# Moving one scan direction's preparation into the scan loop, with a third decay tile and an eleventh slot for expert weights

## What was changed

Of the second direction's preparation only its u projections and conv taps stay ahead of the loop. Its x projection, its dt and both directions' remaining z projections become nine "lazy" products in banks 6 and 7, issued by TensorE ahead of the loop (two) and in units 3 to 13. ScalarE does the Silu, Abs, Relu, Exp, Ln and copies of these in the loop, with table loads in units 1, 11 and 21, and GpSimd does their seven additions, subtractions and products over 864 columns (six new ones after units 7 to 12 and one that moves from unit 4 to 13) and the small splitting operations (units 5 and 6). The first direction's softplus has its last subtraction on VectorE instead of GpSimd, and Ln starts after 1+e. Decay tiles go from two to three, made two units ahead. All three runs of placeholder transposes on TensorE (40, 30 and 4) around the start of the loop are gone. Routing tiles and three tiles of the expert stage share memory with other buffers, which gives room for an eleventh slot and puts the extra half slot (first weights only) outside the mixer's memory, so that it is loaded before the loop; the eleventh slot's second half is loaded after the routed tokens are made, and the loads of the expert stage are issued pair by pair.

```diff
 HALF = W // 2
-C_ROWS = 3
+C_ROWS, DECAYS, FLOWS = 3, 3, 4
 NS, DR = 16, 12
...
-EARLY, MIDDLE, LATE = 7, 1, 2
...
-SKIP_UNITS = (8, 10, 12, 14)
...
+PRELUDE = ([("u", d, c) for d in range(2) for c in range(CH)] + [("z", 0, 0), ("xd", 0, 0)] + [("dt", 0, c) for c in range(CH)])
+READERS = {"u": "v", "z": "a", "xd": "v", "dt": "av"}
+LAZY = ([("z", 0, 1), ("z", 0, 2), ("xd", 1, 0)] + [("dt", 1, c) for c in range(CH)] + [("z", 1, c) for c in range(CH)])
+LAZY_BANK = 6
+PE_LAZY = {3: (2,), 5: (3, 4), 6: (5,), 12: (6, 7), 13: (8,)}
+SKIP_UNITS = {8: (0, 0), 10: (0, 1), NS + 4: (1, 0), NS + 6: (1, 1)}
...
-                sp.wait_ge(made, len(PRELUDE))
+                load_w1(sp, mem, w, SLOTS, loaded)
+                sp.wait_ge(lazy_made, len(LAZY))
...
-                pe.wait_ge(act_freed, freed(job("z", 1, CH - 1), "a"))
-                hold_clock(nc, mem, job_bank("z", 1, CH - 1), 40)
-                pe.wait_ge(act_freed, freed(job("z", 1, 1), "a"))
-                pe.wait_ge(ve_freed, freed(job("z", 1, 1), "v"))
+                for c in range(2):
+                    pe.wait_ge(act_freed, freed(job("dt", 0, c), "a"))
+                    pe.wait_ge(ve_freed, freed(job("dt", 0, c), "v"))
+                    project_lazy(c)
                 spread_b(0)
                 spread_c(0)
-                hold_clock(nc, mem, job_bank("z", 1, CH - 1), 30)
                 for u in range(UNITS):
                     if u + 1 < UNITS:
                         spread_b(u + 1)
+                        spread_c(u + 1)
+                    for k in PE_LAZY.get(u, ()):
+                        project_lazy(k)
...
                         add_y(u - 1)
                     if u in SKIP_UNITS:
-                        add_skip(*divmod(SKIP_UNITS.index(u), 2))
-                    if u == 5:
-                        hold_clock(nc, mem, Y_BANK[1], 4)
+                        add_skip(*SKIP_UNITS[u])
...
                 act.preload_act_table(ACT.Exp)
+                for c in range(CH):
+                    size(c)
                 exp_sizes(0)
-                exp_sizes(1)
-                nc.scalar.activation(mem.dt[1], mem.dt[1], ACT.Relu).then_inc(rest_made, 1)
-                for d in range(2):
-                    log_sizes(d)
+                act.preload_act_table(ACT.Ln)
+                log_sizes(0)
+                act.preload_act_table(ACT.Exp)
                 decay(0)
+                decay(1)
                 for u in range(UNITS):
-                    if u < UNITS - 1:
-                        decay(u + 1)
                     keep_c(u)
-                    if 6 <= u < 6 + 2 * CH:
-                        skip(*divmod(u - 6, CH))
+                    if u + 2 < UNITS:
+                        decay(u + 2)
+                    if u == 1:
+                        for c in range(CH):
+                            silu_channel(1, c)
+                        silu_gate(0, 1)
+                        silu_gate(0, 2)
+                        act.preload_act_table(ACT.Exp)
+                    if 2 <= u < 2 + CH:
+                        skip(0, u - 2)
+                    if u == 4:
+                        keep_xd(1)
+                    if u == 6:
+                        size_and_rest(0)
+                        size_and_rest(1)
+                    if u == 7:
+                        size_and_rest(2)
+                        exp_sizes(1)
+                    if u == 11:
+                        act.preload_act_table(ACT.Ln)
+                        log_sizes(1)
+                        act.preload_act_table(ACT.Exp)
+                    if u == 13:
+                        keep_z(0)
+                        keep_z(1)
+                    if u == 14:
+                        keep_z(2)
+                    if NS <= u < NS + CH:
+                        skip(1, u - NS)
+                    if u == NS + 5:
+                        silu_kept()
+                        act.preload_act_table(ACT.Exp)
                 act.preload_act_table(ACT.Sqrt)
             @block.gpsimd
             def _(pool):
+                chain = Tally(split_chain)
+                mid, low = slice(BC, 2 * BC), slice(2 * BC, SPLIT)
                 def z(u):
                     pool.wait_ge(scanned, u + 1)
+                    if NS - DECAYS <= u < NS:
+                        nc.gpsimd.memset(images(mem.decay[u % DECAYS])[:, :, M - 1:M], 0.0).then_inc(zeroed, 1)
                     pool.wait_ge(c_kept, u + 1)
-                    nc.gpsimd.tensor_tensor(chunks(mem.flow[u % 4]), chunks(mem.flow[u % 4]),
+                    nc.gpsimd.tensor_tensor(chunks(mem.flow[u % FLOWS]), chunks(mem.flow[u % FLOWS]),
                                             mem.c_row[u % C_ROWS].unsqueeze(1).broadcast_to([128, CH, T]), ALU.mult).then_inc(z_made, 1)
-                for k in range(2):
+                def lower_parts(d):
+                    chain.settle(pool, nc.gpsimd.tensor_copy(mem.split[d][mid], mem.xd[d][mid]))
+                    chain.settle(pool, nc.gpsimd.tensor_copy(mem.split[d][low], mem.xd[d][low]))
+                    nc.gpsimd.tensor_tensor(mem.split[d][low], mem.xd[d][low], mem.split[d][low], ALU.subtract).then_inc(split_ready, 1)
+                    pool.wait_ge(split_ready, d + 1)
+                for k in range(DECAYS):
                     nc.gpsimd.memset(images(mem.decay[k])[:, :, 0:1], 0.0).then_inc(zeroed, 1)
-                for d in range(2):
-                    pool.wait_ge(err_done, d + 1)
-                    if d == 0:
-                        pool.wait_ge(ve_freed, freed(job("dt", 0, CH - 1), "v"))
-                    else:
-                        pool.wait_ge(rest_made, 1)
-                    nc.gpsimd.tensor_tensor(mem.dt[d], mem.dt[d], t_exp(d), ALU.subtract).then_inc(less_error, 1)
-                pool.wait_ge(logged, 2)
-                pool.wait_ge(less_error, 2)
-                nc.gpsimd.tensor_tensor(mem.dt[1], mem.dt[1], t_one(1), ALU.add).then_inc(dt1_ready, 1)
+                pool.wait_ge(zeroed, DECAYS)
+                pool.wait_ge(ve_freed, freed(job("xd", 0, 0), "v"))
+                lower_parts(0)
                 for u in range(UNITS - 1):
                     z(u)
-                    if u == 4:
+                    if u == 5:
+                        pool.wait_ge(z_made, u + 1)
+                        pool.wait_ge(high_kept, 2)
+                        pool.wait_ge(lazy_freed, lazy("xd", 1, 0) + 1)
+                        chain.settle(pool, nc.gpsimd.tensor_tensor(mem.xd[1][0:SPLIT], mem.xd[1][0:SPLIT], mem.split[1], ALU.subtract))
+                    if u == 6:
+                        pool.wait_ge(z_made, u + 1)
+                        lower_parts(1)
+                    if u == 7:
+                        pool.wait_ge(exp_done, 2)
+                        nc.gpsimd.tensor_scalar(t_one[1], t_exp[1], 1.0, None, ALU.add).then_inc(one_made, 1)
...
+                        pool.wait_ge(lazy_freed, lazy("dt", 1, CH - 1) + 1)
+                        nc.gpsimd.tensor_tensor(mem.dt[1], mem.dt[1], t_exp[1], ALU.add).then_inc(rest_made, 1)
+                    if u == 9:
+                        pool.wait_ge(one_made, 2)
+                        pool.wait_ge(rest_made, 1)
+                        nc.gpsimd.tensor_scalar(t_exp[1], t_one[1], 1.0, None, ALU.subtract).then_inc(err_done, 1)
+                    if u == 10:
+                        pool.wait_ge(err_done, 1)
+                        nc.gpsimd.tensor_tensor(mem.dt[1], mem.dt[1], t_exp[1], ALU.subtract).then_inc(less_error, 1)
+                    if u == 12:
+                        pool.wait_ge(logged, 2)
+                        pool.wait_ge(less_error, 1)
+                        nc.gpsimd.tensor_tensor(mem.dt[1], mem.dt[1], t_log[1], ALU.add).then_inc(dt1_ready, 1)
+                    if u == 13:
                         pool.wait_ge(dt1_ready, 1)
...
+                def steps():
+                    ve.wait_ge(exp_done, 1)
+                    nc.vector.tensor_scalar(t_one[0], t_exp[0], 1.0, None, ALU.add).then_inc(one_made, 1)
+                    ve.wait_ge(one_made, 1)
+                    chain.settle(ve, nc.vector.scalar_tensor_tensor(t_exp[0], t_one[0], 1.0, t_exp[0], ALU.subtract, ALU.subtract))
+                    ve.wait_ge(ve_freed, freed(job("dt", 0, CH - 1), "v"))
+                    chain.settle(ve, nc.vector.tensor_tensor(mem.dt[0], mem.dt[0], t_exp[0], ALU.subtract))
+                    ve.wait_ge(logged, 1)
+                    nc.vector.tensor_tensor(mem.dt[0], mem.dt[0], t_log[0], ALU.add).then_inc(dt0_ready, 1)
+                    ve.wait_ge(split_ready, 1)
+                    ve.wait_ge(dt0_ready, 1)
+                    nc.vector.tensor_tensor(mem.dtu[0], mem.dt[0], mem.u[0], ALU.mult).then_inc(dtu0_ready, 1)
...
                 taps(1)
-                split_rest(0)
+                split_rest()
                 for c in range(CH):
                     rest_of_size(c)
-                split_rest(1)
```

(102 more changed lines are left out.)

149 lines of the change are left out of this document (74 added, 75 removed).

## The program it belongs to

```python
# 96x96 images, 16x16 patches -> M = 36 tokens of D = 192; DI = 384 inner channels, 16 states
h = fake_quant(conv(x, fake_quant(w)) + b)
def _mamba(h, ...):                       # once forward, once over the tokens turned round
    u, z = split(h @ in_w.T)
    u = silu(causal_conv4(u) + conv_b)
    dt, Bm, Cm = split(u @ xproj_w.T, [12, 28])
    dt = softplus(dt @ dt_w.T + dt_b)
    A = -exp(A_log)
    def step(hst, inp):                   # per token; the state is [DI, 16]
        hst = hst * exp(dt_t[:, :, None] * A) + (dt_t * u_t)[:, :, None] * B_t[:, None, :]
        y = einsum('bdn,bn->bd', hst, C_t)
    return ((y + u * D) * silu(z)) @ out_w.T
h = layernorm(h + h + concat([fwd, bwd]) @ proj_w.T + proj_b)
# 64 experts, one slot each: 192 -> 768 -> 192
xn = l2norm(h); logits = xn @ phin
d = softmax(logits over tokens); c = softmax(logits over experts)
ys = gelu(einsum('bmd,bmn->bnd', xn, d) @ w1[n] + b1[n]) @ w2[n] + b2[n]
out = layernorm(h + einsum('bnd,bmn->bmd', ys, c))
```

## Baseline

| what | value |
|---|---|
| time, median of 3 runs | 390.57 us |
| span of the profiled execution (slowest core) | 385.7 us on the page's core, 386.5 us on core 2 |
| VectorE busy | 217.5 us (56%), 344 instructions |
| TensorE busy (matmuls) | 314.1 us (81%) |
| ScalarE, GpSimd busy | 102.0 us, 83.3 us |
| bytes moved | 86.89 MB, 225 GB/s over the span |
| granted TensorE clock, mean of a die | 0.966 and 0.965 |

### Profiler output for the unedited kernel

One profiled execution on the slowest core, in us unless ns is written; L12 is line 12 of the kernel. 1 busy time (PEld: TensorE's weight loads), 2 busy tenths in 40 slices (PEclk: granted clock), 3 DMA queues, 4 the chain that ended last, 5 costly groups with the idle time before them and its releaser, 6 DMA issues. The chain is left out here.

```text
span 385.7 us, 6086 instructions; the slowest of 8 cores (382.5 to 386.5 us)
## 1 busy us (share of the span) xinstructions
PE 314.1 (81%) x2459; PEld 182.1 (47%) x2459; DVE 217.5 (56%) x344; ACT 102.0 (26%) x233; POOL 83.3 (22%) x58
## 2 busy tenths in 40 slices
PE   1998789995778777788888999999999659689793
PEld 1843368775323333333357444444544325556562
DVE  5899984889999999999957321212112111011113
ACT  2000023677556655455603201000010000000001
POOL 1000313008686666566612000000000000000000
PEclk9999987999699999999999699999999898999998
DMA  7999201999998000300007879999999999999990
GB/s 196 339 320 212 55 0 26 305 313 341 338 347 292 1 3 0 123 0 0 2 0 208 284 219 311 340 341 337 346 346 343 349 337 348 307 336 337 347 334 28
DMA packets 12036, 86.89 MB, mean 225 GB/s; under 512 B 1580, under 2 KB 2332, under 8 KB 3368
## 3 DMA queue, kind: packets, MB, share of 16 engines
q1 hardware_dynamic: 12008, 86.50, 68.9%
HBM read 86.27 MB, written 0.22 MB: 224 GB/s over the span
## 5 line engine op out<-in xcount | busy, mean ns | idle before, releaser
L771 POOL TENSOR_TENSOR flow<-flow,c_row 128x864 f32<-128x864 f32 x31 | 62.5, 2017 | 34.1 <-DVE flow L882 34.1
L882 DVE TENSOR_TENSOR_SCAN flow<-decay,psum 128x864 f32<-128x864 f32 x32 | 62.5, 1953 | 1.0
L585 PE MATMUL psum<-flow,ident 128*128 128x432 f32 x128 | 56.4, 564 | 3.3 <-POOL flow L771 2.0
L721 ACT ACTIVATE decay<-dt,a_neg 128x280 f32<-128x280 f32 x96 | 43.6, 518 | 43.2 <-DVE flow L882 38.9
L1302 DVE TENSOR_TENSOR share<-psum,owner 128x288 f32<-128x288 f32 x16 | 7.3, 457 | 80.3 <-PE psum L1224 80.3
L1266 ACT ACTIVATE ys<-psum 128x192 f32<-128x192 f32 x16 | 5.3, 331 | 144.0 <-PE psum L1216 144.0
L1216 PE MATMUL psum<-early_slots,hidden 128*32 128x192 f32 x552 | 29.9, 343 | 11.3 <-DMA early_slots<-in_experts 9.5
L866 DVE TENSOR_TENSOR psum<-dtu,psum 128x864 f32<-128x864 f32 x32 | 34.0, 1061 | 3.1
L1170 PE MATMUL psum<-early_slots,xs 128*16 128x384 f32 x252 | 33.4, 517 | 0.4 <-PEq L972 0.4
L144 PE MATMUL psum<-ident 128*128 128x128 f32 x256 | 31.8, 280 | 1.0 <-PEq L521 1.0
L585 PEld LDWEIGHTS psum<-flow,ident 128*128 128x128 f32 x128 | 22.5, 196 | 21.3 <-issue 11.3
(11 more groups left out here) (196 smaller groups left out, 387.5 us busy)
## 6 DMA issues: line engine op xcount, KB each, us to landing
early_slots<-in_experts SPq DMA_DIRECT2D x42, 1152.0 KB, 28.0
late_slots<-in_experts SPq DMA_DIRECT2D x12, 1152.0 KB, 31.9
middle_slot<-in_experts SPq DMA_DIRECT2D x6, 1152.0 KB, 36.3
early_slots<-in_x_rest SPq DMA_DIRECT2D x4, 1512.0 KB, 18.7
w_slot<-in_experts SPq DMA_DIRECT2D x2, 1152.0 KB, 22.7
early_slots<-in_experts SPq DMA_DIRECT2D x2, 768.0 KB, 34.0
pack<-in_pack SPq DMA_DIRECT2D x1, 1201.5 KB
early_slots<-in_x_own SPq DMA_DIRECT2D x1, 864.0 KB, 8.2
```

Of the source, the lines that this page charges most:

```text
L585: last = nc.tensor.matmul(bank(mem, Y_BANK[d] + a, HALF), mem.ident, half(mem.flow[u % 4], a), start=u == 0, stop=n == NS - 1)
L721: last = nc.scalar.activation(images(chunk(mem.decay[u % 2], c))[:, :, live], images(chunk(mem.dt[d], c))[:, :, live], ACT.Exp, scale=mem. ...
L771: nc.gpsimd.tensor_tensor(chunks(mem.flow[u % 4]), chunks(mem.flow[u % 4]), mem.c_row[u % C_ROWS].unsqueeze(1).broadcast_to([128, CH, T]), ...
L882: nc.vector.tensor_tensor_scan(tile[:, order], mem.decay[u % 2][:, order], in_psum()[:, order], 0.0, ALU.mult, ALU.add).then_inc(scanned, 1)
```

## On the chip

New time over old: 0.9662, so faster.

The changed kernel takes 377.71 us (median of 4 runs, 377.35 to 378.68), the kernel before 391.26 us beside it (389.65 to 392.21): a ratio of 0.9662 with a 95% interval of 0.9621 to 0.9702, 13.2 us less. Its profiled execution took 378.68 us, and its slowest core, core 3, has a span of 376.8 us. Ratios and averages here leave out the few runs in which the cores of a die ran longer at a lower granted clock.

The account below looks back on a forecast made before the run. VectorE was taken to bound the kernel up to the mixer's end, then expert weight loads at 340 GB/s; 390.6 - 9.4 + 2.5 - 3.5 - 3.5 = 376.7, stated as 376.5 us, range 371.5 to 382.5.

Parts of the forecast that it names:

- first and largest term: Start of the loop: Exp of 0.93 us plus five VectorE passes, 6.2 us in all, start it about 9.4 us earlier.
- what the loop gives back: In the loop: GpSimd's added passes, partly hidden, cost 2.5 us of the earlier start.
- what the loads bring: Expert weights: 3.5 us from the half slot loaded before the loop and 3.5 us from less idle DMA time.
- GpSimd's work against its slack: Units 7 to 13: seven passes of about 2.0 us, 14 us, against some 8 us of slack there.
- The ring of four tiles: In the loop: the ring of tiles hides part of GpSimd's work beyond its slack; no separate size given.
- The new table loads of ScalarE: In the loop: they should hide behind three decay tiles, with no cost counted.
- The strongest way to a slower kernel: Loop: TensorE without placeholders stays at clock 0.50, loses 1 us in each of 27 units, about 403 us; slower 0.03.
- The idle stretch: DMA at 220 to 225 us: about 3.0 us idle for want of a slot; the eleventh slot brings 3.5 us.
- The half slot's load: Ahead of the loop: takes 1.18 MB off the tail, 3.5 us at 340 GB/s.

## Afterwards

### Why the prediction was right, and which of its terms missed

The forecast was 376.5 us with a range of 371.5 to 382.5; 377.71 was measured. It was right in direction and size, and for its first and largest term in mechanism. Two of the terms were off: what the loop gives back was put 1 us too small, and what the loads bring 1.4 to 3.7 us too large, by how one measures it. "Average span" below is the span averaged over the eight cores and all runs of a kernel.

**The main cause: VectorE's work for the second direction no longer stands between the first direction's softplus and the loop.** Forecast was a loop that begins 9.4 us earlier, from a chain of Exp and five VectorE passes of at most 1.06 us. Measured: the first product of the loop went from 93.66 to 84.23 us in the median of the cores, 9.4 us, and five more traces with this way to the loop have it at 83.0 to 84.1 us. Before, 15.6 us lay between the end of the first direction's sizes and that product, and 6.3 after. With this mixer and the old loads the kernel took 383.35 us beside 391.36 for the kernel before (ratio 0.9821, 0.9789 to 0.9854), with the old mixer and the new loads 386.67 (ratio 0.9916, 0.9874 to 0.9957): the mixer is the larger part. Its two terms, the earlier start less what the loop gives back, were forecast at 6.9 us; with the old loads the kernel gained 7.0 us by that ratio, and 6.6 in the average span.

A piece of that start is contention that went away. In the trace before, the subtraction over 864 columns (L855) took 1.06 us at 87.38 us and 2.77 us at 88.99, and the product dt*u (L908) 2.75 us, each while GpSimd ran its own passes; after, that product takes 1.06. The two passes together lost 3.4 us to it, a part of the 9.4. The Trainium skill, page "SBUF — State Buffer", section "Who interferes with whom", says that a VectorE instruction with two SBUF inputs contends with a GpSimd instruction that reads SBUF, and that one with at most one SBUF input, outside the two-port modes, does not. The traces agree with both halves: in the loop, where VectorE's product and scan each have one input in PSUM, they stay at 1.06 and 1.95 us although GpSimd ran back to back.

**The loop: forecast 2.5 us back, measured 3.5.** The time from first product to last scan's end grew from 101.46 to 105.25 us in the median of the cores, and to 104.96 in their mean. GpSimd got seven passes over 864 columns in units 7 to 13, and two of them, with one input, took 2.37 us where the forecast had about 2.0. Its product then came late, TensorE in its order could not sum, the spread of B for the next unit stood behind that sum, and VectorE waited 2.62 us at the 13th product (core 3). The forecast counted GpSimd's work against its slack, but not what TensorE does behind a wait: busy for 0.95 of 2 us from 122 to 124 us, it had a granted clock of 0.50 instead of 1.00 from 124 to 126, and its sum, skip product and spread took 4.0 us together, 2.6 two units earlier at 1.00. So about 1.5 of the 2.62 us come from the clock. With three of the passes left out, which leaves out the rounding correction of the second direction's softplus, the wait at the 13th product was gone on all cores, no core had a half clock between 120 and 128 us, and the loop took 102.5 us. The ring of four tiles, which the prediction counted on to hide a part, could not help: what ran out was not tiles but TensorE's order. The new table loads of ScalarE did hide: the loads at 90.16 and 93.18 us took 1.28 us each and no product or scan near them waited for a decay; all 32 scans together had 1.1 us of idle time before them, 1.0 before the change.

The Trainium skill, page "ScalarE: Activation LUTs", section "What ACT_TABLE_LOAD costs", gives about 1283 ns for the load and about 1380 ns for a drain, 2.66 us for a switch. The trace has 1.28 us for the load and shows no gap behind it: the load at 90.16 ends at 91.44, and the next Silu begins at 91.46.

**The strongest way to a slower kernel did not come.** It was that TensorE, without placeholder transposes, stays at half clock and falls behind the scans for most of the loop. On core 3 the granted clock was 0.50 from 88 to 100 us, TensorE being busy all of 96 to 98 us, and 0.98 from 100 to 102 us. This early half clock cost 1.0 to 1.2 us on five of the cores, those on which it lasted into the fifth unit, to 96 us or later; on the other three the clock was back before that. With 34 placeholders put back the kernel took 378.22 us, no less than the 377.71 without them, but the clock still fell to about half for some microseconds on every core. So the placeholders brought nothing; what the loop would take without any half clock is not shown.

**The loads: forecast 7.0 us, measured 3.7 in the traces, 5.2 to 5.6 in the runs with the new mixer, and 3.3 to 4.3 with the old one.** Both mechanisms were there. The idle stretch closed: between 220 and 225 us the DMA engines move 335 GB/s after, 133 before, and of the 30 us behind the first load after the mixer they stood idle for 1.8 us in the median of the cores, about 5 before. That is some 3 of the 3.5 us forecast for it. The half slot's load was issued as the loop began, and so left the tail. But the term was figured as if the last byte set the end. With loads that come sooner, the end passed to TensorE. The changed kernel asks for first weights five pairs ahead instead of four, so five second halves are the last loads in a row; from the landing of the last load that was waited for, 23.8 to 25.5 us pass to the end (8.6 to 8.9 before, on seven of the cores), through the last group's full 8 us on TensorE. With first weights four pairs ahead, and nothing else changed, the last awaited load landed 8.6 to 8.9 us before the end on every core again, and the stretch from the mixer's end to the kernel's end was 174.5 us in its trace instead of 177.0. The gain is smaller or less sure in the times: the ratio to the kernel before was 0.9646 (0.9603 to 0.9690) where the changed kernel has 0.9662 (0.9621 to 0.9702), and the average span was 13.12 us below that of before instead of 11.85, so 1.3 us more. That the order of the last loads held back a part of the gain is shown, that it is all of the missing part is not.

What the half slot is worth by itself stays open. With its load put behind the mixer that stretch grew by 1.8 us in the trace, while its bytes at 340 GB/s are 3.5 us; but against the kernel before beside it the average span lost 3.5 us, and the ratio rose from 0.9662 to 0.9774, 4.3 us.

**How close the sum came is partly luck.** The terms by the traces are -9.4 + 3.5 - 3.7 = -9.6 us, 4.3 less than the 13.9 forecast, while the measured times differ by 13.2 (11.7 to 14.8). The profiled execution of the kernel before took 389.15 us against a median of 391.26, and that of the changed kernel 378.68 against 377.71, which gives 3.1 of the 3.6 us between them: the two traces stand at near ends of their kernels' scatter. The average span fell from 385.49 to 373.64 us, 11.9 in all, 6.6 of it with the new mixer alone and 5.2 more with the new loads. The rest up to 13.2 lies in how far the slowest core stands out from the others and in which runs of the kernel before stood beside; the terms of the forecast say nothing of either.

### What to carry to other kernels

Read the time between the last input of a chain and its first consumer: work of others in that gap on the same in-order engine is the cheapest to move, and it can go as far as it fits beside the bottleneck engine, with the helper's backlog counted per unit of the loop and with the in-order engine between the two as the thing that runs out first. Where that engine is TensorE, look at the granted clock behind its waits: here it fell to half, and the wait more than doubled by it. When transfers limit a stretch, don't value a saved byte by its bandwidth alone: look at which engine ends the last group and in what order the last loads come, because the saving stops where that engine takes over. Compare traces core by core at fixed marks, since one trace against another can differ from the medians of the times by some microseconds, and hold kernels that did not run beside each other against the kernel before that ran beside each.

### What was not expected of the hardware

GpSimd's one-input pass over 128x864 f32 (TENSOR_SCALAR) took 2.37 us, longer than its two-input pass of the same size, 2.00 to 2.02 us. The Trainium skill, page "GPSIMD Engine Reference", section "3.1 Elementwise — side-by-side cycle accounting", calls about 2.6 cycles per element the floor of two inputs and 1.8 the best case of a tight loop; by these figures the one-input pass would be the shorter, and the measurement here says otherwise.

The eight cores, with the same program, lost time in the loop in three ways: cores 3 to 7 of the changed kernel at the fifth, sixth and 13th product (loops of 105.2 to 105.4 us), core 2 at the 13th alone, 2.75 us, and cores 0 and 1 in smaller pieces from the eleventh to the 18th (104.2 to 104.6 us for these three). The same patterns come back on other cores in the other runs. Most of the waits fall into or right behind a stretch of half clock: on cores 3 to 7 the granted clock is at 0.50 until 96 to 100 us and near that again between 120 and 128, on core 2 until 94 and again around 123, on core 0 until 92, around 114 and around 142 us, where its 11th and 18th products wait 0.8 and 0.9 us. Core 1 has its second half clock around 114 us too, but its waits, and those of core 0 at the 14th and 15th product, 0.4 to 0.8 us each, stand at full clock. The kernel before had its half clock as well, for 7 to 10 us at the start of the loop, and lost nothing there.
